# Routing sums of the second image in another PSUM bank, the places' sum later, GpSimd normalising four tiles with two operations, transposed halves signalled one by one, half of a weight split moved to a later stage

**Trace summary.** One profiled execution on the slowest core, in us unless ns is written; L12 is line 12 of the kernel. 1 busy time (PEld: TensorE's weight loads), 2 busy tenths in 40 slices (PEclk: granted clock), 3 DMA queues, 4 the chain that ended last, 5 costly groups with the idle time before them and its releaser, 6 DMA issues. The chain is left out here.

```text
span 1080.2 us, 29595 instructions
## 1 busy us (share of the span) xinstructions
PE 994.9 (92%) x10661; PEld 870.3 (81%) x10661; DVE 743.3 (69%) x2085; ACT 624.2 (58%) x1571; POOL 534.1 (49%) x870
## 2 busy tenths in 40 slices
PE   6899999999869999999999859999998599799996
PEld 5678888888659999999999738888887488688885
DVE  6999999999736866666666635666887787644442
ACT  5667777777644455555554535555655466566651
POOL 4678888888762222222222123433565345655531
PEclk9999999999989999999999859999999799899998
DMA  7111101110000000000000000113312222122100
GB/s 213 32 32 32 29 29 29 29 33 13 3 2 2 2 0 0 0 0 0 0 0 1 1 12 21 58 39 118 118 40 79 78 80 79 59 84 83 45 25 19
DMA packets 44227, 41.01 MB, mean 38 GB/s; under 512 B 4948, under 2 KB 41464, under 8 KB 44152
## 3 DMA queue, kind: packets, MB, share of 16 engines
q1 hardware_dynamic: 41080, 31.63, 9.1%
q0 software_dynamic: 3072, 8.39, 2.5%
HBM read 19.04 MB, written 20.98 MB: 37 GB/s over the span
## 5 line engine op out<-in xcount | busy, mean ns | idle before, releaser
L751 ACT ACTIVATE hid<-bank,enc_b 128x256 f32<-128x256 f32 (+1 forms) x231 | 109.3, 473 | 58.6 <-PE bank L90 58.6
L88 PE MATMUL bank<-xn_t,enc_w 128*128 128x256 f32 (+1 forms) x462 | 132.8, 287 | 1.5 <-DVE xn_t L634 1.5
L90 PE MATMUL bank<-xn_t,enc_w 128*128 128x256 f32 (+1 forms) x462 | 129.1, 279 | 0.0
L89 PE MATMUL bank<-xn_t,enc_w 128*128 128x256 f32 (+1 forms) x462 | 129.0, 279 | 0.0
L421 POOL TENSOR_TENSOR V<-V 128x512 f32<-128x512 f32 x64 | 82.8, 1293 | 56.1 <-DVE V L342 51.5
L712 POOL TENSOR_TENSOR e_agg<-e_agg,eps 128x2 f32<-128x2 f32 (+1 forms) x33 | 9.1, 275 | 198.2 <-DVE e_agg L619 198.2
L88 PEld LDWEIGHTS bank<-xn_t,enc_w 128*128 128x128 f32 x462 | 87.4, 189 | 7.4 <-issue 5.5
L464 ACT ACTIVATE V<-bank 64x128 f32<-64x128 f32 x256 | 69.5, 272 | 39.8 <-PE bank L301 34.0
L90 PEld LDWEIGHTS bank<-xn_t,enc_w 128*128 128x128 f32 x462 | 87.6, 190 | 0.0
L89 PEld LDWEIGHTS bank<-xn_t,enc_w 128*128 128x128 f32 x462 | 87.4, 189 | 0.0
L1078 POOL TENSOR_TENSOR kq<-trig,gg 128x40 f32<-128x40 f32 (+1 forms) x65 | 18.5, 284 | 120.6 <-PE bank L1138 105.5
(11 more groups left out here) (324 smaller groups left out, 3335.4 us busy)
## 6 DMA issues: line engine op xcount, KB each, us to landing
V<-in_x_t SPq DMA_DIRECT2D x64, 128.0 KB, 2.2
rows<-h SPq DMA_DIRECT2D x16, 512.0 KB, 2.8
out<-h SPq DMA_DIRECT2D x16, 512.0 KB
ffn_raw<-in_ffn_w SPq DMA_DIRECT2D x2, 1024.0 KB, 7.7
th<-in_enc_w SPq DMA_DIRECT2D x1, 896.0 KB, 6.3
V<-in_qkv_w SPq DMA_DIRECT2D x3, 256.0 KB, 3.9
r_h<-rows,idx POOLq DMA_INDIRECT x32, 2.9
out<-f_res,idx POOLq DMA_INDIRECT x32, 2.4
```

Source lines behind the costliest of these rows:

```text
L88: nc.tensor.matmul(out, lhs[HI], rhs[HI], start=start, stop=False)
L89: nc.tensor.matmul(out, lhs[HI], rhs[LO], start=False, stop=False)
L90: return nc.tensor.matmul(out, lhs[LO], rhs[HI], start=False, stop=stop)
L751: nc.scalar.activation(hid[:, c, 0:n], ring[c % RING][:, 0:n], ACT.Gelu, bias=b1[:, c:c + 1]).then_inc(gelu_done, 1)
```

**Starting point.**

| what | value |
|---|---|
| median of 3 runs | 1081.93 us (1080.14 to 1085.02) |
| profiled execution, its time | 1081.95 us |
| profiled execution, its span | 1080.2 us |
| mean granted TensorE clock | 0.963 of full speed |
| TensorE busy in the span | 994.9 us (92%) |
| VectorE busy | 743.3 us (69%) |
| ScalarE busy | 624.2 us (58%) |
| GpSimd busy | 534.1 us (49%) |

**Reference program.**

```python
# h is (2, 4097, 256); x = layernorm(h)
weights = (x @ wr + br)[..., 0]
_, idx = top_k(weights, 2048)
sel_idx = idx[:, :2047]
sel = take_along_axis(x, sel_idx[:, :, None], axis=1)
hid = gelu(sel @ w1 + b1)                 # w1: 256 x 1024
y = (hid @ w2 + b2)                       # w2: 1024 x 256
y = y * take_along_axis(weights, sel_idx, axis=1)[..., None]
processed = zeros_like(x).at[batch_idx, sel_idx].set(y)
h = h + (processed + x)
```

**Modification.** The routing sums of image 1 that stand at a chunk go to `ps_y[1]`, those at `HALF_WAY` and `LATE` stay in `ps_t0`; the places of most jobs move by one chunk, and job 10 (`spots`, the sum that yields the gather's indices of image 1) moves from chunk 7 of unit 2 to the middle of its results. VectorE reads it ahead of `statistics(4)`. TensorE gets a wait at chunk 2 of every unit for the results of the unit before. GpSimd normalises with one subtraction and one multiplication of 128x1024 in place of four operations of 128x256. The two halves of a transposed unit are signalled and split one after the other. The low parts of the second weights are made by GpSimd in the feed-forward, behind the gather of unit 1, in eight operations, in place of the last eight steps of retrieval's split. The diff, in which retrieval's calls pass `lambda k: g["bank"][7]` as `bank_of` too:

```diff
                 def extra(s):
-                    if LOW_FROM <= s < LOW_FROM + SPLIT_STEPS:
+                    if LOW_FROM <= s < LOW_FROM + SPLIT_STEPS // 2:
                         split(s - LOW_FROM)
...
         dve.wait_ge(f["sums_ready"], r + 1)
-        done(V.scalar_tensor_tensor(out=f["over"], in0=ps[:, 0:NCAND], scalar=float(ROUTED), in1=place_c[:, C_UNIT + r:C_UNIT + r + 1].to_broadcast([P, NCAND]),
+        done(V.scalar_tensor_tensor(out=f["over"], in0=bank_of(r)[:, 0:NCAND], scalar=float(ROUTED), in1=place_c[:, C_UNIT + r:C_UNIT + r + 1].to_broadcast([P, NCAND]),
...
         pe.wait_ge(f["sums_wanted"], r + 1)
-        nc.tensor.matmul(ps[:, 0:NCAND], ones, f["cnt"], start=True, stop=True).then_inc(f["sums_ready"], 1)
+        nc.tensor.matmul(bank_of(r)[:, 0:NCAND], ones, f["cnt"], start=True, stop=True).then_inc(f["sums_ready"], 1)
...
         hid_ready, gelu_done, hid_high, hid_split = sem("f_hid_ready"), sem("f_gelu_done"), sem("f_hid_high"), sem("f_hid_split")
-        y_ready, res_ready = sem("f_y_ready"), sem("f_res_ready")
+        y_ready, res_ready, w2_split, centred = sem("f_y_ready"), sem("f_res_ready"), sem("f_w2_split"), sem("f_centred")
         ps_t0, ps_t1 = g["bank"][0:2]
...
-        JOBS = {(0, 4): 0, (0, 7): 1, (0, HALF_WAY): 2, (0, LATE): 3, (1, 1): 4, (1, 4): 5, (1, 7): 6, (1, HALF_WAY): 7, (1, LATE): 8, (2, 1): 9, (2, 7): 10}
-
-        def jobs_until(u):
-
-            return sum(at[0] < u or at[0] == u and at[1] not in (HALF_WAY, LATE) for at in JOBS)
+        JOBS = {(0, 5): 0, (0, FC): 1, (0, HALF_WAY): 2, (0, LATE): 3, (1, 2): 4, (1, 5): 5, (1, FC): 6, (1, HALF_WAY): 7, (1, LATE): 8, (2, 2): 9, (2, HALF_WAY): 10}
+
+        def jobs_until(u, within=False):
+
+            return sum(at[0] < u or within and at[0] == u and at[1] not in (HALF_WAY, LATE) for at in JOBS)
+
+        def bank_of(k):
+
+            return ps_t0 if any(j == k and at[1] in (HALF_WAY, LATE) for at, j in JOBS.items()) else ps_y[1]
...
                     pool.wait_ge(rstd_ready, u + 1)
-                    pool.wait_ge(xt_ready, u)
+                    pool.wait_ge(xt_ready, u * KC)
                     pool.wait_ge(sw_ready, u)
-                    for i in range(UNIT):
-                        n = nc.gpsimd.tensor_scalar(xn[:, i, :], hc[:, m, i, :], ln_agg[:, i, 0:1], ln_rstd[:, i:i + 1], ALU.subtract, ALU.mult)
-                    n.then_inc(xn_ready, 1)
+                    mean, rstd = (ap.unsqueeze(2).to_broadcast([P, UNIT, DIM]) for ap in (ln_agg[:, :, 0], ln_rstd[:, :]))
+                    nc.gpsimd.tensor_tensor(xn[:, :, :], hc[:, m], mean, ALU.subtract).then_inc(centred, 1)
+                    pool.wait_ge(centred, u)
+                    nc.gpsimd.tensor_tensor(xn[:, :, :], xn[:, :, :], rstd, ALU.mult).then_inc(xn_ready, 1)
...
                 gather(nc, pool, g, g["route"][0], hc, 1)
+                for k in range(FC):
+                    part = slice(KC * FH + k * DIM, KC * FH + (k + 1) * DIM)
+                    n = nc.gpsimd.tensor_tensor(g["ffn_hl"][:, LO, part], g["ffn_raw"][:, part], high(g["ffn_hl"][:, HI, part]), ALU.subtract)
+                n.then_inc(w2_split, 1)
                 for u in range(UNITS):
...
                 def low_xt(u):
-                    dve.wait_ge(xt_high, u + 1)
                     for k, src in enumerate((ps_t0, ps_t1)):
-                        t = nc.vector.tensor_tensor(xn_t[:, LO, k, :], src[:, :], high(xn_t[:, HI, k, :]), ALU.subtract)
-                    t.then_inc(xt_split, 1)
+                        dve.wait_ge(xt_high, u * KC + k + 1)
+                        nc.vector.tensor_tensor(xn_t[:, LO, k, :], src[:, :], high(xn_t[:, HI, k, :]), ALU.subtract).then_inc(xt_split, 1)
...
-                find = route_vector(nc, dve, g, f, ps_t0)
+                find = route_vector(nc, dve, g, f, bank_of)
...
                             find["digit"](c)
-                        if u == 2 and 2 <= c < 5:
-                            find["rows"](c - 2)
+                        if u == 2 and c in (3, 5, 7):
+                            find["rows"](c // 2 - 1)
                         route((u, c + 1))
...
                         weigh(u + 1, 1 - m)
+                    if u == PACK // UNIT - 2:
+                        route((u, HALF_WAY))
                     if exists(u + 2):
...
                         aggregate(u + 2)
-                    route((u, HALF_WAY))
+                    if u != PACK // UNIT - 2:
+                        route((u, HALF_WAY))
                     route((u, LATE))
...
                 def high_xt(u):
-                    act.wait_ge(xt_ready, u + 1)
                     after(act, hid_ready, u * FC)
                     for k, src in enumerate((ps_t0, ps_t1)):
-                        t = nc.scalar.activation(xn_t[:, HI, k, :], src[:, :], ACT.Copy)
-                    t.then_inc(xt_high, 1)
+                        act.wait_ge(xt_ready, u * KC + k + 1)
+                        nc.scalar.activation(xn_t[:, HI, k, :], src[:, :], ACT.Copy).then_inc(xt_high, 1)
...
             def _(pe):
-                job = route_tensor(nc, pe, g, f, ps_t0)
+                job = route_tensor(nc, pe, g, f, bank_of)
...
                     pe.wait_ge(xn_ready, u + 1)
-                    after(pe, xt_split, u)
+                    after(pe, xt_split, u * KC)
                     after(pe, f["sums_read"], jobs_until(u - 1))
...
                             t = nc.tensor.transpose(dst[:, i * P:(i + 1) * P], xn[:, i, k * P:(k + 1) * P], ident)
-                    t.then_inc(xt_ready, 1)
+                        t.then_inc(xt_ready, 1)
...
                         turn(u)
-                    pe.wait_ge(xt_split, u + 1)
                     for c in range(FC):
+                        if c == 2:
+                            after(pe, res_ready, u * HC)
                         route((u, c))
...
                         for k in range(KC):
+                            if c == 0:
+                                pe.wait_ge(xt_split, u * KC + k + 1)
                             t = product(nc, ring[c % RING][:, :], parts(lambda e: w1[:, e, k, c * P:(c + 1) * P]),
...
                         after(pe, res_ready, (u - 1) * HC + c + 1)
+                        if c == 0:
+                            route((u, FC))
+                        else:
+                            after(pe, f["sums_read"], jobs_until(u, True))
                         for i in range(2):
+                            if first(u) and c == 0 and i == 0:
+                                pe.wait_ge(w2_split, 1)
                             if c == 1 and exists(u + 1):
                                 if i == 0:
-                                    pe.wait_ge(xt_split, u + 2)
+                                    pe.wait_ge(xt_split, (u + 2) * KC)
                                 route((u, (HALF_WAY, LATE)[i]))
...
                             y = ps_y[c][:, i * DIM:(i + 1) * DIM]
```

More of the change, by code:

```diff
@@ L1101, in _ @@
             def _(pe):
-                job = route_tensor(nc, pe, g, f, g["bank"][7])
+                job = route_tensor(nc, pe, g, f, lambda k: g["bank"][7])
                 def route(s):
@@ L1260, in step @@
                             dve.wait_ge(wr_loaded, 3 * 16)
-                find = route_vector(nc, dve, g, f, g["bank"][7])
+                find = route_vector(nc, dve, g, f, lambda k: g["bank"][7])
                 def extra(s):
@@ L1332, with route_vector @@
 Q_NEED, Q_RANK, Q_COLS, Q_SPOT = NCAND, 64, 128, 192
-def route_vector(nc, dve, g, f, ps):
+def route_vector(nc, dve, g, f, bank_of):
     V = nc.vector
@@ L1413, in threshold, with prefix @@
         V.tensor_reduce(f["above"], gt, AX_X, ALU.add).then_inc(f["sums_wanted"], 1)
-    def prefix():
+    def prefix(ps):
         done(V.tensor_tensor_scan(rank, ones[:, 0:COLS], ps[:, Q_COLS:Q_COLS + COLS], 0.0, ALU.mult, ALU.add))
@@ L1423, in ties @@
         dve.wait_ge(f["sums_ready"], ROUNDS + 1)
+        ps = bank_of(ROUNDS)
         V.tensor_scalar(f["wanted"], ps[:, Q_NEED:Q_NEED + 1], -1.0, float(ROUTED), ALU.mult, ALU.add)
-        prefix()
+        prefix(ps)
         V.tensor_scalar(rank, rank, f["wanted"], None, ALU.is_le).then_inc(f["sums_read"], 1)
@@ L1433, in ranks @@
         dve.wait_ge(f["sums_ready"], ROUNDS + 2)
-        prefix()
+        prefix(bank_of(ROUNDS + 1))
         V.tensor_tensor(rank, rank, gt, ALU.mult).then_inc(f["sums_read"], 1)
@@ L1458, in spots @@
         dve.wait_ge(f["sums_ready"], ROUNDS + 3)
-        spot, sums = f["spot"], ps[:, Q_SPOT:Q_SPOT + 2 * PACK].rearrange("p (e n) -> p e n", e=2)
+        spot, sums = f["spot"], bank_of(ROUNDS + 2)[:, Q_SPOT:Q_SPOT + 2 * PACK].rearrange("p (e n) -> p e n", e=2)
         done(V.tensor_scalar(spot, sums[:, 0, :], float(P), None, ALU.mult))
@@ L1466, in route_vector, with route_tensor, prefix_sums @@
             "threshold": threshold, "ties": ties, "ranks": ranks, "places": places_of, "rows": rows, "spots": spots}
```

(12 more changed lines are left out.)

**Forecast.** TensorE was taken to bound the feed-forward. Gains of 3.5 (unit 2, net of the gather), 2.4 (count waits), 0.8 (halves) and 0.5 (retrieval) sum to 7.2 us, giving 1074.7; predicted 1074.5 us, range 1069 to 1080.5.

**Outcome.** The edit cost 0.92% of the run time.

The changed kernel takes 1094.11 us (median of 4 runs, 1089.63 to 1095.30) against 1082.07 us before (median of 4, 1080.14 to 1085.02): the ratio is 1.0092 with a 95% interval of 1.0065 to 1.0118. It is slower by about 12 us in the medians, by about 10 us (7 to 13) by the ratio. The profiled execution is the fastest of the four, 1089.63 us with a span of 1087.8, so its trace shows the loss at its smallest; the other three had a lower mean granted clock (0.955 to 0.958 against 0.963).

The account below looks back on a forecast made before the run.

Parts of the forecast that it names:

- GpSimd's wider normalisation isn't on the path elsewhere: In the feed-forward outside unit 2, GpSimd's wider normalisation was taken to cost nothing; no size was given.
- Unit 2's gain: In unit 2, about 10.5 us of an 11.1 us excess removed, mostly the places' sum's 7.2 us wait for GpSimd's marks.
- The gather exposed behind the sum: After unit 2's later sum, TensorE waits about 4.6 us at chunk 2; with late gelu and lower clock, 7 us lost.
- The way to the other side that the prediction named: Gather's chain empties TensorE longer, gelus 12 us late, unit 3 paced by ScalarE at low clock: 1084 us; slower, chance 0.07.
- The two waits for a count's reading: Ahead of the transposes, waits of 3.4 us go; the last chunk's split costs perhaps 1 us back: 2.4 us gained.
- the halves: Signalling the transposed unit's halves singly brings the first chunk forward by some 0.8 us.
- Retrieval's relief: In retrieval's last steps, eight splits fewer may give 0.5 us.

**Why the prediction was wrong.**

The prediction was 1074.5 us, from a sum of gains of 7.2 us, with a range of 1069 to 1080.5; measured were 1094.1 us against 1082.1, 12 us slower.

**The step that failed: "GpSimd's wider normalisation isn't on the path elsewhere".** Only GpSimd's own time was weighed, and that did fall as meant: its two operations took 4.0 us together in the mean of seven normalisations, in place of 6.1 (once 9.9). What they do to VectorE was left out. While GpSimd ran the first of its operations with two tensor inputs, a VectorE operation of 128x4 elements that takes 0.18 us took 1.89 to 2.02 us in each of the seven normalisations, and in unit 0 one of 128x33 beside the second operation took 1.87 in place of 0.34. With GpSimd's four operations with per-partition scalars put back alone, everything else of the change kept, the kernel took 1084.3 us against 1094.1: this is the main cause, 9.8 us of the 12 (9 of 10 by the ratios to the kernel before). VectorE's busy time fell with it from 765.1 to 745.4 us, and TensorE's waits for VectorE's counts from 8.0 to 0.2. The traces show 6.4 us of it in the feed-forward, 232.5 us long against 238.9; the rest is in executions that were not traced. Put alone into the kernel before, the long operations cost 5.4 us (1087.7 against 1082.3). That VectorE has slack as an average (70% busy) was no protection. In units 0 to 2 it carries the token search, a serial chain of counts with TensorE's sums between, beside the splits that TensorE waits for; in unit 1 it was busy 29.6 us of 36.0.

**Unit 2's gain: the mechanism right, the size short.** About 10.5 us were to go, and the unit fell from 35.0 to 26.9 us, 8.1. The wait of the places' sum (whose result gives the gather's indices of image 1) for GpSimd's marks is gone. Of the 2.4 us that are missing, 1.1 are a wait for VectorE's hidden low parts; the others are not traced to a cause.

**The gather exposed behind the sum: right in kind, mis-sized.** Foretold were a wait of 4.6 us at chunk 2 and 7 us in all; the wait was 3.1 us, but unit 3 grew by 13.5. From the sum's end to the end of the statistics passed 9.9 us (10.2 foretold):

```profile
945.06 0.17 DVE L1461 TENSOR_SCALAR th<-bank 128x16 f32<-128x16 f32 x1 [4.03 <-PE bank L1498]
...
953.56 1.41 DVE L1671 BATCH_NORM_STATS2 f_raw<-r_h 128x6 f32<-128x256 f32 x4 [7.70 <-DMA r_h<-rows,idx]
955.00 0.88 DVE L1725 SCALAR_TENSOR_TENSOR f_res<-bank,f_sw,f_res 128x256 f32<-128x256 f32 x2
```

The term that was off is the sum's place in the unit. Before, it ended 2.5 us ahead of the transposes; it was put about 7 us later than that, and ended 16.6 us behind the transposes' start, because VectorE's row operations now stand at chunks 3, 5 and 7, ahead of the splits that the results need, at a granted clock of 0.67 in that stretch. With GpSimd's small normalisations put back this distance was 13.1 us and unit 3 still took 36.3. So even there the later sum gained nothing: units 2 and 3 took 64.3 us together with the sum late and 61.4 with it at chunk 7, and the medians (1084.3 and 1083.0 us, ratios to before 1.0009 and 1.0007) are not apart.

The way to the other side that the prediction named, the gather's chain delaying ScalarE's gelus until unit 3 is paced by ScalarE at a low clock, did come about, in this unit. ScalarE waited 16.9 us for the statistics of unit 4, and was then busy for 10.8 of 11 us while TensorE's granted clock was 0.84 (columns: the window, its length, busy time of PE, PEld, DVE, ACT and POOL, granted clock, DMA share, GB/s):

```profile
956.00:967.00 11.00, 10.03 (x36) 7.97 (x37) 7.78 (x13) 10.78 (x20) 9.54 (x7) 0.84 0.28 97
```

It took back what unit 2 gained, as named, but it isn't what made the kernel 12 us slower: with the sum and VectorE's rows alone put back the kernel took 1093.0 us.

**The two waits for a count's reading and the halves: right at their place, lost further on.** The waits went; the first chunk of unit 0 began 2.5 us behind the transposes' start in place of 4.5, more than the 0.8 foretold; with the small normalisations unit 0 was 3.8 us shorter, though one sum of it had also moved behind the next transposes. But with normalisation, sum and rows all put back, what remained of the change took 1083.0 us, no faster than before (1082.3): unit 1 was 1.9 and unit 2 1.3 us longer there. TensorE waited there 0.8 us for counts that VectorE had not made, and 2.3 us for the split of the last hidden chunk of unit 0, which stands behind a count; 1 us had been allowed for it. A wait that ends with a serial chain of VectorE was moved here and not removed; that only a shorter chain would take it away is argued, not tried.

**Retrieval's relief: not measurable.** 0.5 us was put down for it. With the split put back there beside the small normalisations the ratio to the kernel before was 0.9995 (0.9981 to 1.0010), against 1.0009 (0.9994 to 1.0025) with the split in the feed-forward. If anything, the move costs: the feed-forward was 1.7 us longer with it in the traces, and in unit 0 VectorE's weighing was slower for it.

**What to carry to other kernels.**

Before moving or widening GpSimd work, look at what VectorE does in the same microseconds. A GpSimd operation with two tensor inputs can hold a tiny VectorE operation for its whole length, so fewer and faster GpSimd operations made this kernel slower, and cutting them short won back about a third by the ratios (1.0066 against 1.0092, the intervals overlapping); the kind with per-partition scalars, slower on GpSimd, left VectorE nearly alone. When waits of the busiest engine all end with one other engine's serial chain, price a change by what it adds to that chain as well as by the waits that it removes.

**What the runs showed of the hardware.**

GpSimd's kinds of operation differ in what they do to VectorE. With per-partition scalars (128x256, 1.27 us) VectorE's operation of 128x4 passed in 0.17 us during it; with two tensor inputs (128x1024, 1.9 us) it took 1.89, and against eight pieces of 128x256 it took 0.61 in unit 0. With per-partition scalars it was GpSimd that grew longer: four operations took 5.1 us in the last units and 9.89 once in the kernel before.

TensorE's clock turned the same wait into a larger loss in one execution and not in another. At the same place of unit 1, behind the same wait of 3.1 us for a count, the profiled execution of the changed kernel kept a granted clock of 1.00 (2.4 GHz), and the one with the places' sum put back, whose unit 1 has the same instructions, fell to a mean of 0.56, near 1.2 GHz:

```profile
892.00:897.00 5.00, 1.90 (x10) 1.19 (x8) 4.90 (x7) 3.98 (x8) 4.77 (x3) 1.00 0.30 105
897.00:901.50 4.50, 4.50 (x20) 3.65 (x21) 4.01 (x9) 2.60 (x5) 3.59 (x4) 1.00 0.24 67
```

```profile
895.00:900.00 5.00, 1.91 (x9) 1.20 (x7) 4.90 (x7) 4.01 (x8) 4.77 (x3) 0.98 0.30 105
900.00:907.50 7.50, 7.49 (x20) 5.94 (x21) 4.43 (x10) 3.23 (x6) 4.10 (x4) 0.56 0.24 71
```

The same twenty matmuls took 4.5 us in one and 7.5 in the other, and unit 1 took 36.0 and 39.0 us. That this is what sets the changed kernel's other three runs (1093.2 to 1095.3 us, mean clock 0.955 to 0.958) 3.5 to 5.7 us above the profiled one (1089.6, 0.963) is likely by those means but was not traced in them.
